# Expert stage written out step by step: experts kept in registers, transposes in mid-step, one row load and one output operation a tile

### What does this kernel compute?

```python
x = x + tanh(g_xattn) * cross_attention(layernorm(x), ctx, ctx, indicators, Wq, Wk, Wv, Wo)
# the stage that the change touches; x is (2, 1024, 256), 8 experts, F = 1024
xn = layernorm(x)
expert_id = argmax(xn @ wr + br)                  # one expert a token
h = gelu(xn @ w1[e] + b1[e])                      # 256 -> 1024
y = h @ w2[e] + b2[e]                             # 1024 -> 256, of the token's expert
out = x + tanh(g_ffn) * y
```

### What does the change do?

All 28 steps are written out. Each engine reads the packed experts of all tiles (eight to a number, three numbers) into registers once; the tables that pack them are shorter. The two transposes of a tile stand behind chunks 2 and 3 of the eight chunks of the step instead of ahead of it. A ring of eight row tiles takes one load a tile instead of two; the first four loads are issued together, ahead of weight pieces 7 and 8. The expert's bias times the gate is added to the row while it waits, and the result is one operation behind the matmuls. The output layer runs as three products of 256 columns into one bank instead of one of 512 and one of 256. On VectorE the low half of a weight piece now comes ahead of the low half of the transposed tile. The low half of the last tile is made on VectorE, in two parts, instead of on GpSimd.

```diff
-        def fsteps(eng, body):
-            for s in range(FPEEL):
-                body(s, s % GROUP)
-            with eng.Fori(FPEEL // GROUP, NT // GROUP) as q:
-                for r in range(GROUP):
-                    body(GROUP * q + r, r)
-            for s in range(NT - NT % GROUP, NT + FLAG):
-                body(s, s % GROUP)
+        def fsteps(body):
+            for s in range(NT + FLAG):
+                body(s, s % 2)
...
+        def experts(eng):
+            regs = [eng.value_load(qtab[0:1, q:q + 1], min_val=0, max_val=NE ** DIGITS - 1) for q in range(QP)]
+            return lambda t: regs[t // DIGITS] // NE ** (t % DIGITS) % NE
...
-            def load_rows(t, buf, sems):
-                r = sp.value_load(rtab[0:1, bass.ds(t, 1)], min_val=0, max_val=NE * CAP)
-                if isinstance(t, int) and t == 0:
-                    sp.wait_ge(padded, 16 * (PAD_SPLIT[1] + 1))
-                    sp.wait_ge(pool_padded, 16 * (NE - PAD_SPLIT[1]))
-                    for i in range(ROWS):
-                        sp.wait_ge(row_free[i], 16 * (T // ROWS))
-                sp.dma_start(buf, rowbuf[bass.ds(r, P), :]).then_inc(sems, 16)
-            for t in range(FIRST):
-                wait(sp, f_xn, t - 1)
-                load_rows(t, ra[:, t % 2, :], ld_ra[t % 2])
-                if t in (1, 2):
-                    load_piece(EARLY + t - 1)
+            for i in range(ROWS):
+                sp.wait_ge(row_free[i], 16 * (T // ROWS))
+            sp.wait_ge(padded, 16 * (PAD_SPLIT[1] + 1))
+            sp.wait_ge(pool_padded, 16 * (NE - PAD_SPLIT[1]))
+
+            def load_rows(t):
+                r = sp.value_load(rtab[0:1, t:t + 1], min_val=0, max_val=NE * CAP)
+                sp.dma_start(rr[:, t % RING, :], rowbuf[bass.ds(r, P), :]).then_inc(ld_r[t % SEMS], 16)
+            for t in range(SEMS):
+                load_rows(t)
+            for p in (EARLY, EARLY + 1):
+                load_piece(p)
...
-                        wide = (ps[6 + par][:, :], hh[:, par, c, :], 2 * D)
-                        narrow = (ps[6 + par][:, 0:D], hl[:, par, c, :], D)
-                        for i, (dst, l, n) in enumerate((wide, narrow) if c < FC - 1 else (narrow, wide)):
-                            ins = pe.matmul(dst, l, part_of(e_out, at, n), start=(c == 0 and i == 0),
-                                            stop=(c == FC - 1 and i == 1))
+                        for i, (l, q) in enumerate(((hh, 0), (hh, 1), (hl, 0))):
+                            ins = pe.matmul(ps[6 + par][:, 0:D], l[:, par, c, :],
+                                            part_of(e_out, 2 * WE + (2 * c + q) * D, D),
+                                            start=(c == 0 and i == 0), stop=(c == FC - 1 and i == 2))
                         if c == FC - 1:
                             ins.then_inc(f_y, 1)
+                    if fhas(s, 1) and fhas(s, 2) and c in (2, 3):
+                        turned(s - 1, c - 2)
...
+                if fhas(s, 5):
+                    t = s - 5
+                    dve.wait_ge(f_pre, t + 1)
+                    wait(dve, f_sc[t % OUTS], 16 * (t // OUTS))
+                    dve.wait_ge(f_y, t + 1)
+                    dve.scalar_tensor_tensor(yo[:, t % OUTS, :], ps[6 + t % 2][:, 0:D], gate_s[:, :],
+                                             rr[:, t % RING, 0:D], ALU.mult, ALU.add).then_inc(f_yo, 1)
...
+                if s - 1 in AT_FSTEP:
+                    low_of_piece(AT_FSTEP[s - 1])
                 if fhas(s, 1):
-                    t = s - 1
+                    t, r = s - 1, rr[:, (s - 1) % RING, :]
                     dve.wait_ge(f_xh, t + 1)
                     dve.tensor_tensor(fxl[:, 1 - par, :, :].rearrange("p k m -> p (k m)"), ps[1 - par][:, 0:D],
                                       fxh[:, 1 - par, :, :].rearrange("p k m -> p (k m)"),
                                       ALU.subtract).then_inc(f_xl, 1)
-                if isinstance(s, int) and s - 1 in AT_FSTEP:
-                    low_of_piece(AT_FSTEP[s - 1])
-                if fhas(s, 2):
+                    if t == 0:
+                        dve.wait_ge(ld_b2, 16)
+                    dve.wait_ge(f_xn, t + 1)
+                    dve.scalar_tensor_tensor(r[:, 0:D],
+                                             b2t[:, :, :].rearrange("p e d -> p (e d)")[:, bass.ds(expert(t) * D, D)],
+                                             gates[:, 3:4], r[:, 0:D], ALU.mult, ALU.add).then_inc(f_pre, 1)
+                    dve.tensor_copy(ids[:, t, :], r[:, D + 2:D + 3]).then_inc(f_id, 1)
+                if 0 <= s - 2 < NT - 1:
                     t = s - 2
                     dve.wait_ge(f_ge, 2 * (t + 1))
                     wait(dve, f_y, t - 1)
                     dve.tensor_copy(hh[:, par, :, :], hid[:, par, :, :]).then_inc(f_hh, 1)
+                elif s - 2 == NT - 1:
...
+                    for half in range(2):
+                        c = slice(half * FC // 2, (half + 1) * FC // 2)
+                        dve.wait_ge(f_ge, 2 * t + half + 1)
+                        dve.tensor_copy(hh[:, par, c, :], hid[:, par, c, :]).then_inc(f_hh, 1)
+                        dve.wait_ge(f_hh, t + half + 1)
+                        dve.tensor_tensor(hl[:, par, c, :], hid[:, par, c, :], hh[:, par, c, :],
+                                          ALU.subtract).then_inc(f_last, 1)
```

More of the change, by code:

```diff
@@ L61, in gated_cross_attention_then_routed_ffn @@
     FLAG = 5
+    RING = 8
+    OUTS = 4
+    SEMS = 4
     ctx = ExitStack()
@@ L160, in gated_cross_attention_then_routed_ffn @@
         lane = sb("lane", [P, 1], F32)
[L163 to L168, removed]
+        DIGITS = 8
+        QP = -(-NT // DIGITS)
+        assert NE ** DIGITS <= 2 ** 24
+        epad = sb("epad", [P, QP, DIGITS], F32)
+        epow = sb("epow", [P, QP, DIGITS], F32)
         qtab = sb("qtab", [P, QP], I32)
+        qsum = sb("qsum", [P, QP], F32)
+        gate_s = sb("gate_s", [P, 1], F32)
         pad_rows = sb("pad_rows", [P, RW], F32)
@@ L282, in gated_cross_attention_then_routed_ffn @@
         n_ok = sem("n_ok")
-        ld_ra = [sem("ld_ra0"), sem("ld_ra1")]
-        ld_rb = [sem("ld_rb0"), sem("ld_rb1")]
+        ld_r = [sem(f"ld_r{i}") for i in range(SEMS)]
         f_xn = sem("f_xn")
@@ L293, in gated_cross_attention_then_routed_ffn @@
         f_y = sem("f_y")
-        f_t1 = sem("f_t1")
-        f_t2 = sem("f_t2")
+        f_pre = sem("f_pre")
+        f_last = sem("f_last")
         f_yo = sem("f_yo")
         f_id = sem("f_id")
-        f_sc = [sem("f_sc0"), sem("f_sc1")]
+        f_sc = [sem(f"f_sc{i}") for i in range(OUTS)]
         block = ctx.enter_context(nc.Block())
-        NCONSTS = 14
+        NCONSTS = 14 + DIGITS
         def wait(eng, s, v):
@@ L368, in gated_cross_attention_then_routed_ffn @@
         assert max(AT_FSTEP) < FPEEL - 1
-        assert all(s + 1 <= p // 2 + (2, 4)[p % 2] for s, p in AT_FSTEP.items())
+        assert all(s <= p // 2 + (1, 3)[p % 2] for s, p in AT_FSTEP.items())
         def load_piece(p):
@@ L472, in _, with fbody @@
             sp.wait_ge(rows_ok, 1)
-            def load_rows(t, buf, sems):
-                r = sp.value_load(rtab[0:1, bass.ds(t, 1)], min_val=0, max_val=NE * CAP)
-                if isinstance(t, int) and t == 0:
-                    sp.wait_ge(padded, 16 * (PAD_SPLIT[1] + 1))
-                    sp.wait_ge(pool_padded, 16 * (NE - PAD_SPLIT[1]))
-                    for i in range(ROWS):
-                        sp.wait_ge(row_free[i], 16 * (T // ROWS))
-                sp.dma_start(buf, rowbuf[bass.ds(r, P), :]).then_inc(sems, 16)
-            for t in range(FIRST):
-                wait(sp, f_xn, t - 1)
-                load_rows(t, ra[:, t % 2, :], ld_ra[t % 2])
-                if t in (1, 2):
-                    load_piece(EARLY + t - 1)
[L488 to L498, removed]
-                    load_piece(AT_FSTEP[s - 1] + 2)
-            fsteps(sp, fbody)
+            for i in range(ROWS):
[9 more added lines that the diff above has]
+                load_piece(p)
+            def fbody(s, par):
+                if s - 1 in AT_FSTEP and AT_FSTEP[s - 1] + 2 < NP:
+                    load_piece(AT_FSTEP[s - 1] + 2)
+                if s + SEMS < NT:
+                    sp.wait_ge(f_xn, s + 1)
+                    wait(sp, f_yo, s + SEMS - RING + 1)
+                    load_rows(s + SEMS)
+            fsteps(fbody)
         @block.gpsimd
@@ L535, in _ @@
             pool.wait_ge(ids_set, ROWS)
+            for d in range(DIGITS):
+                pool.memset(epow[:, :, d:d + 1], float(NE ** d)).then_inc(consts, 1)
             pool.memset(row[:, :, D + 3:D + 4], 0.0).then_inc(consts, 1)
@@ L584, in fbody @@
                 if fhas(s, 5):
-                    pool.wait_ge(f_id, s - 5 + 1)
-                    pool.wait_ge(f_yo, s - 5 + 1)
+                    t = s - 5
+                    pool.wait_ge(f_id, t + 1)
+                    pool.wait_ge(f_yo, t + 1)
```

(125 more changed lines are left out.)

30 lines of the change are left out of this document (9 added, 21 removed).

### Where does the old version spend its time?

How to read it: one execution, slowest core, us unless ns; L and a number is a source line. 1 busy time by engine, 2 the same in 40 slices (tenths; PEclk the granted TensorE clock), 3 DMA queues, 4 the chain that set the end, 5 groups by cost and what they waited for, 6 DMA issues and landing times.

```text
span 371.2 us, 9904 instructions
## 1 busy us (share of the span) xinstructions
PE 317.5 (86%) x2824; PEld 249.3 (67%) x2825; DVE 269.7 (73%) x723; ACT 218.1 (59%) x847; POOL 154.4 (42%) x136
## 2 busy tenths in 40 slices
PE   4999997988889998998783079999999989999980
PEld 4897765666667876776672066776767767768750
DVE  2799656789898888888866938999975564656642
ACT  1358569995958886877732347776744444344320
POOL 8061022334434443553522404264645463646552
PEclk9999999999999999999997569999999999999997
DMA  6940420340404110000117485767622222221110
GB/s 204 363 144 1 141 87 2 128 129 29 143 29 144 41 34 29 28 28 28 43 45 252 151 280 172 246 212 260 201 72 58 65 57 63 59 66 36 47 38 1
DMA packets 27821, 38.56 MB, mean 104 GB/s; under 512 B 3145, under 2 KB 23717, under 8 KB 27653
## 3 DMA queue, kind: packets, MB, share of 16 engines
q1 hardware_dynamic: 22245, 30.94, 25.7%
q0 software_dynamic: 2016, 4.63, 3.6%
q10 hardware_dynamic: 3520, 2.49, 2.3%
HBM read 32.62 MB, written 6.34 MB: 105 GB/s over the span
## 4 chain that ended last, share of the span: by engine, by line
PE 61%; ACT 13%; DVE 12%; issue 5%; DMA 4%; POOL 2%; SPq 0%; ACTq 0%; DVEq 0%; POOLq 0%
PE ps L907 18%; PE ps L919 15%; ACT WALL L645 8%; PE ps L843 8%; PE ps L809 6%; PE ps L822 3%; DVE ptl L1108 2%; PE ps L762 2%; PE ps L779 2%; PE ps L742 2%; DMA stage<-in_L_ffn_w_dram 2%; ACT WALL L395 2%; DMA WALL<-in_L_xattn_Wk_dram 1%; PE ps L882 1%; POOL WALL L564 1%
## 5 line engine op out<-in xcount | busy, mean ns | idle before, releaser
L907 PE MATMUL ps<-fxh,WALL 128*128 128x128 f16 x736 | 95.0, 223 | 2.9 <-issue 1.5
L645 ACT ACTIVATE WALL<-ps,nb 128x77 f32<-128x77 f32 x256 | 79.1, 368 | 27.7 <-DVE nb L1035 23.5
L709 ACT ACTIVATE hid<-ps,b1c 128x128 f32<-128x128 f32 x184 | 52.6, 371 | 58.0 <-PE ps L907 57.5
L907 PEld LDWEIGHTS ps<-fxh,WALL 128*128 x736 | 66.1, 99 | 26.8 <-issue 6.8
L582 POOL TENSOR_TENSOR hl<-hid,hh 128x1024 f16<-128x1024 f32 x23 | 50.3, 2187 | 77.1 <-DVE hh L1193 77.1
L907 PE MATMUL ps<-fxl,WALL 128*128 128x128 f16 x368 | 73.8, 222 | 0.0
L919 PE MATMUL ps<-WALL,hh 128*128 x184 | 69.4, 381 | 1.8 <-DVE yo L1179 1.8
L564 POOL TENSOR_TENSOR WALL<-WALL,rz 128x1232 f32<-128x1232 f32 x16 | 36.1, 2255 | 66.5 <-DVE rz L1094 66.5
L645 ACT ACTIVATION_READ_ACCUMULATOR WALL<-ps,nb 128x1 f32 x256 | 62.7, 250 | 0.0
L919 PE MATMUL ps<-WALL,hl 128*128 x184 | 49.8, 273 | 0.0
L809 PE MATMUL ps<-WALL,xth 128*128 128x462 f16 (+1 forms) x192 | 48.5, 336 | 0.4 <-ACT WALL L645 0.4
(11 more groups left out here) (145 smaller groups left out, 586.7 us busy)
## 6 DMA issues: line engine op xcount, KB each, us to landing
stage<-in_L_ffn_w_dram SPq DMA_DIRECT2D x16, 1024.0 KB, 5.4
ra<-rowbuf SPq DMA_DIRECT2D x23, 130.0 KB
rb<-rowbuf SPq DMA_DIRECT2D x23, 130.0 KB, 2.2
WALL<-in_x_dram SPq DMA_DIRECT2D x4, 512.0 KB, 10.8
xr<-in_x_dram ACTq DMA_DIRECT2D x16, 128.0 KB, 2.1
WALL<-in_L_xattn_Wq_dram SPq DMA_DIRECT2D x1, 1024.0 KB, 9.7
WALL<-in_L_xattn_Wv_dram SPq DMA_DIRECT2D x1, 1024.0 KB, 10.9
WALL<-in_L_xattn_Wo_dram SPq DMA_DIRECT2D x1, 1024.0 KB, 12.2
```

What stands on the lines that cost most here:

```text
L645: ins = act.activation(probs[:, par, h * KEYS:(h + 1) * KEYS], S[g][:, (h - h0) * KEYS:(h - h0 + 1) * KEYS], ACT.Exp, bias=nb[:, h:h + 1], ...
L709: ins = act.activation(hid[:, par, cc, :], ps[2 + 2 * par + g][:, c * P:(c + 1) * P], ACT.Gelu, bias=b1c[:, bass.ds(e * FC + cc, 1)], scal ...
L907: ins = pe.matmul(dst, part_of(e_in, q * WE + k * F + c * P, P), r[:, par, k, :], start=(k == 0 and i == 0), stop=(k == DK - 1 and i == 2))
```

### How long did it take before?

| | |
|---|---|
| median of 3 runs | 372.08 us (371.9 to 374.27) |
| span of the profiled execution | 371.2 us |
| PE busy | 317.5 us (86%) |
| DVE busy | 269.7 us (73%) |
| ACT busy | 218.1 us (59%) |
| chain that ended last | PE 61%, ACT 13%, DVE 12%, issue 5%, DMA 4% |
| L402, low half of a weight piece (DVE) | x18, 2095 ns each |
| L1179, output with gate and residual (DVE) | x23, 1201 ns each |
| PE busy in 280:290, 290:300, 300:310 us | 9.96, 10.00, 9.02 us |
| PE clock granted in 200:210, 210:220, 220:230 us | 0.50, 0.50, 0.99 |

### What did the forecast say?

The prediction took the expert stage to be bound by PE. Its terms, -9.7 us in the steps, +3.5 at the start and -3.7 at the end, sum to -9.9, so 362 us, range 357 to 367.

### Faster or slower?

The kernel now needs 5.4% more time.

The changed kernel takes 391.97 us (median of 4, 390.84 to 393.49), against 371.99 us for the kernel before beside it: a ratio of 1.0541, 95% interval 1.0492 to 1.0589. It is 20 us slower, where 362 us was forecast. The profiled execution has a span of 389.1 us, 17.9 us more than the 371.2 us of before.

A forecast was written before the change was run, and what follows sets the result against it.

The forecast's parts named there:

- The split, priced at nothing: Output layer's chunks: columns that PE streams stay the same; one more weight load should hide behind 256 columns.
- 5.6 us a step, so 9.7 us gained in 20 steps: Expert stage, step 5 to the last hidden layer: 5.6 us a step instead of 6.08, 112 us, 9.7 us less.
- VectorE lose about 0.4 us a step: Steps that split weights: VectorE loses about 0.4 us a step, so they run at PE's pace too.
- that price for the bias operation: Weight steps on VectorE: the bias operation takes 1.2 us beside GpSimd.
- 3.5 us lost at the start: Start: piece 7 issued nearly 3 us later, its low half (2.1 us) first; of 5 us, 3.5 remain at step 5.
- slack: Steps 3 and 4: their slack lets only 3.5 of the start's 5 us remain at step 5.
- 3.7 us gained at the end: End: last tile's matmuls no longer wait 1.80 us, one operation follows instead of three; about 3.7 us less.
- The forecast of the other side: Nine weight steps: ScalarE-VectorE chain about 6.8 us each; with late start, 376 us; slower by over 1% had chance 0.05.

### Why was the prediction wrong?

**The main cause.** The kernel became 5.4% slower because the output layer's product of 512 columns was split into two of 256, which lie at two places in the weights. Both places depend on the expert, so for each of a step's eight chunks PE sets up six addresses in registers instead of five. The kernel before with one more address a chunk, and no product, column or weight load more, took 394.75 us, 1.0557 of the kernel before (1.0526 to 1.0588). The changed kernel with its three products but one of them at a fixed place, five addresses again, took 375.1 us, 1.0023 (0.9997 to 1.0049).

**The split, priced at nothing.** This was the step that failed. The prediction said that the columns stay the same and that "one more weight load in a chunk should hide behind 256 columns". The sentence itself is right, since nine products and nine loads cost 0.03 us a step more than eight once the address was fixed. What the prediction did not count was the address. It looked at columns and at weight loads, and left out the instruction between them. In the changed kernel a full step takes 6.66 us, and 5.62 us with the product of 512 columns put back (this kernel leaves w2's low product out of the sum): 1.04 us for eight chunks, so 0.13 us for each added address. Over some 20 full steps that comes to 21 us. The kernel before lost 20 to 22 us by the sixth address, the changed one 19 us of its stage; its steps that also split weights lost less, 6.98 against 6.31 us.

**It could have been read before.** Step 3 of the kernel before has hidden products alone, at full clock (granted 1.00). Its eight chunks, of six small products and four addresses each, start 0.52 us apart (seven of them from 222.33 to 226.00 us), which is 0.13 us for each address. The array alone can go faster: in step 2 of the changed kernel such chunks ran 0.33 us apart at full clock for 1.3 us, right behind a stretch at half clock.

```profile
221.14 0.22 PE L893 MATMUL ps<-fxl,WALL 128*128 128x128 f16 x1
...
222.14 0.22 PE L893 MATMUL ps<-fxl,WALL 128*128 128x128 f16 x1
```

Our reading, which no run tested, is that addresses had been set up ahead during the slow stretch. At 0.13 us each, an estimate from step 3, five addresses want 0.65 us a chunk and six want 0.78 us. The array wants 0.66 us for a chunk, from the closest starts of products of 128, 256 and 512 columns (0.056, 0.11 and 0.22 us). The full chunks lie 0.66 us apart with five addresses and 0.78 to 0.80 us with six. So PE was all but limited by two things at once, and the prediction saw one. PE's busy share, 10.00 of 10 us at 290 to 300 us in both kernels, cannot tell them apart.

**5.6 us a step, so 9.7 us gained in 20 steps.** From the first hidden product of step 5 to the last of all, the changed kernel lost 13.9 us; with the product of 512 columns back it gained 4.3 us. The pace came true for the steps behind the weight pieces: 5.62 us against 6.03. Hiding the transposes, dropping the loop and one output operation less on VectorE did this together; no run parts them. It was wrong for the steps that split weights: with the product of 512 columns back these took (287.76 - 243.56) / 7 = 6.31 us, 5 us over the forecast in seven steps. The prediction let VectorE lose about 0.4 us a step there; its busy time went from 5.63 to 5.72 us instead (39.38 and 40.06 us in seven steps). It has fewer operations, but the normalising one moved into GpSimd's time. It took 2.05 us beside GpSimd's subtraction of 2.13 us; in the kernel before it was mostly issued just ahead of that (242.20 against 242.36 us in step 6) and took 0.41 us, and the output operation paid there, with up to 1.45 us for what takes 0.48 us alone. The prediction expected that price for the bias operation, which took 0.47 us. The Trainium skill, page "SBUF — State Buffer", section "SBUF: two separate sides", says that VectorE and GpSimd share a pair of ports, and that whichever starts first holds it for its whole instruction, where VectorE's operation is in a two-port mode or has two inputs in SBUF. The trace agrees in the main: the normalising operation, begun 0.23 us behind the subtraction, ended 0.15 us after it (245.45 and 245.30 us), and the one begun ahead of it took 0.41 us. That this is what holds the weight steps above 6 us is argued from the trace and not tested.

**3.5 us lost at the start.** The mechanism was right in part, the size was not: the first product of step 5 came 6.6 us late. Of these, 1.4 us were there at the first transposes (216.09 against 214.73 us). The prediction had no term for that: with shorter tables VectorE turned to the weight pieces earlier, and GpSimd's last padding transfer, for which the row loads wait, took 2.75 us instead of 0.96 (seen in every trace, moved by no run). Piece 7 was issued at 217.26 instead of 213.67 us, 3.6 us later, 2.2 of them for its place behind the row loads, where nearly 3 were forecast. Its low half (2.29 us) then stood ahead of step 3's operand. Steps 3 and 4 had no slack to give back: step 3 started 5.7 us late (227.91 against 222.26), and the next low half, ahead of step 4's operand, ran beside GpSimd's subtraction and took 4.00 us. The address set-ups of step 4 are in the 6.6 us too. With the low halves moved back behind the tile's work (and the product of 512 columns back) the stage was 3.2 us shorter, 150.8 against 154.0. Loading the pieces earlier as well brought nothing in the times (368.28 against 368.24 us), since a row tile then waited behind them.

**3.7 us gained at the end.** The mechanism was right, the size too large: from the last hidden product to the end it took 13.8 us, against 16.4 before (354.85 to 371.2), 2.6 us less, and as much less with the product of 512 columns back (358.04 to 371.8).

**The forecast of the other side** was a chain of ScalarE and VectorE in the weight steps, for 376 us. The direction came true by another mechanism, which was on no list of rivals.

### What carries over to other kernels?

Where operands are addressed by a register, count the address set-ups of an inner step as a limit of their own beside columns and weight loads, and price them in a stretch where the matmuls are small. Where a second address would be needed, neighbouring columns are cheaper as one wide product than as two, even when the columns are equal. A wide product leaves VectorE the sum of its two halves; what that costs in the changed kernel, where VectorE is busy for 5.72 us of each weight step, no run here shows, and no kernel here that adds up all of the output was shown to be faster than the one before. When an operation is moved, or the work ahead of it gets shorter, look at what GpSimd does at its new time.

### What did the runs show of the hardware that was not expected?

- Setting up an address from a register is listed with 46 ns, but each one added to a full step cost 0.13 us (6.66 against 5.62 us, and 7.05 against 6.03 us, for eight of them). In a stretch of small products the pace was 0.13 us for each address too (0.52 us for four).
- A ninth product and weight load of 256 columns in place of half a product of 512 cost 0.03 us a step.
- VectorE's normalising operation on 128x256 floats took 0.41 us alone, or begun 0.16 us ahead of a GpSimd subtraction, and 2.05 us begun 0.23 us behind one. A fused operation from SBUF and PSUM, the output of the changed kernel, kept 0.48 us throughout (0.476 to 0.483).
- An indirect transfer issued by GpSimd was listed with 0.96 us when a VectorE operation of 2.28 us on SBUF began 0.24 us behind it, and with 2.75 us when one had begun 0.36 us ahead of it.
- A row load of 130 KB issued behind a weight piece of 1 MB reached VectorE 4.2 us after the one ahead of it (221.69 against 217.51 us); with all four rows issued first, and nothing else changed, it was 1.2 us (218.33 against 217.09 us).
